# A three-layer attention block whose LayerNorm work, split of maxima and value projection are dealt out anew between the engines

## The chip, the core and the metric

The kernel runs on one core of a Trainium2 chip. The core has five engines, each with its own queue of instructions that runs in order: PE (TensorE, matrix products into PSUM; PEld are its weight loads), DVE (VectorE), ACT (ScalarE), POOL (GpSimd) and SP (SyncE, which here only issues DMAs). Engines wait for one another through semaphores. The metric is the device time of one execution in microseconds, median of several runs.

## The reference

Sixteen batches of 128 tokens with 128 features pass through a cross attention to a context (layer CROSS0), a self attention with gates (SELF1), a second cross attention (CROSS1) and an MLP. All attention has 16 heads of 8 features. Cut to what matters here:

```python
# CROSS0: x_q = x, x_kv = context, both modulated after LayerNorm
xq, xkv = ada_ln(x_q, t_vec, Wss_q), ada_ln(x_kv, t_vec, Wss_kv)
q = xq @ Wq + bq;  k, v = split(xkv @ Wkv + bkv)
attn = softmax(einsum('bqhd,bkhd->bhqk', q, k) / sqrt(8))
x = x + (einsum('bhqk,bkhd->bqhd', attn, v) @ Wp + bp)
# SELF1
q, k, v = split(modulate(ln(x), shift_a, scale_a) @ W_qkv + b_qkv)
x = x + gate_a * (softmax(q k^T * scale) v @ W_proj + b_proj)
# CROSS1
q = ln(x) @ W_qc + b_qc;  k, v = split(ln(context) @ W_kvc + b_kvc)
x = x + (softmax(q k^T * scale) v @ W_cproj + b_cproj)
# MLP
x = x + gate_m * (gelu(modulate(ln(x), shift_m, scale_m) @ W_mlp1 + b_mlp1) @ W_mlp2 + b_mlp2)
```

## The kernel before

A **unit** is one batch in one layer: 48 units, done one after the other. A **group** g is four units; its LayerNorm, transposes and projections are made together: groups 0 to 3 are CROSS0, 4 to 7 SELF1, 8 to 11 CROSS1, and 12 to 15 have only the LayerNorm of the MLP. Everything after a short head runs in **ticks**, from -6 to 56, written out by hand on each engine; tick t finishes unit t and prepares later ones. `front(tick, step)` names the group for which this tick is `step` ticks from its first unit, so a step with its own number falls into every fourth tick. The prediction names the four kinds of tick by what they carry:

- the **norm tick** (t mod 4 = 2): the statistics of x's next group (DVE, `norm_stats`), their inverse root and the column `offset` = -mean x root (POOL, `inverse_root`), and the normalisation of four batches on ACT (`normalise_act`, L717: four instructions that wait for `offset`);
- the **turn tick** (3): PE turns the normalised batches, ACT modulates them;
- the **q tick** (0): q is projected (PE, `project_qk`), its top bf16 part leaves PSUM through ACT (`first_part`, L731), what is left of it through DVE (`leave_rest`, L934);
- the **k tick** (1): the same for k, then the group's values: `project_v` (PE, L482) and `copy_values` (ACT, L741).

An fp32 row of q or k becomes three bf16 parts: the top one as said, and a middle and a low one that POOL splits from the rest (`split_rest`: a cast, L1142, and a subtraction, L1144). SP then moves all parts with DMAs into stacks, six moves for each of q and k (`move_parts`): q's top part in the group's q tick, the middle and low parts of both in the norm tick, and k's top part in the q tick behind that, four ticks ahead of the group's first unit. PE's `scores` of a group's first unit, three units ahead, wait until its stacks have landed.

Each tick t also has the loop of its units, in two halves c = 0 and 1 (eight heads each). For unit t+3: `scores` (PE, L499) into the one pair of banks `score_ps`, the row maximum (DVE, `row_max`, L942); `scores` of a half wait until the maximum before has been taken. `split_max` (POOL, L1129 and L1131) parts that maximum in two bf16 numbers. In the next tick PE turns it (`turn_max`, L508), DVE copies it, and SP moves it into rows of the stack. For unit t: `keyed_scores` (PE, L524) into the one pair `keyed_ps`, the exponential (ACT, `exponentials`, L751), `attend` (PE, L538); the second half of `keyed_scores` waits for the first exponential. For unit t-1: the summed heads leave PSUM (ACT, `copy_summed`, L759), are turned, divided (DVE, L957 and L961), turned back (PE, `turn_attn`, L554), copied (ACT, `copy_attn_t`, L767), and projected in the next tick (PE, `project_out`, L559). All results of PE except scores share a ring of four PSUM banks; `at_tick` lists their order, and `take` waits until the bank's fourth-last use has been read.

The functions that the change touches, as they stand before it:

Of the kernel before, what the change touches and what calls it, by code (L numbers as in the profile page):

```python
# [8 lines left out]
ALU = mybir.AluOpType  # L9
# [15 lines left out]
PER = 4  # L25
GROUPS = UNITS // PER
# [30 lines left out]
def build(nc, x, ctx_1024, cond_1024, L0_xcond_Wq, L0_xcond_bq, L0_xcond_Wkv, L0_xcond_bkv,  # L57
# [12 lines left out]
    with ExitStack() as stack:  # L70
# [89 lines left out]
        stat_step = [sem("x_stat_step"), sem("c_stat_step")]  # L160
        rstd_ready = [sem("x_rstd_ready"), sem("c_rstd_ready")]
        normed_ready = [sem("x_normed_ready"), sem("c_normed_ready")]
        normed_ps = [sem("x_normed_ps"), sem("c_normed_ps")]
        normed_t_ready = [sem("x_normed_t_ready"), sem("c_normed_t_ready")]
        qk_ps, hi_ready, rest_ready, split_ready = sem("qk_ps"), sem("hi_ready"), sem("rest_ready"), sem("split_ready")
# [69 lines left out]
        def at_tick(tick):  # L235

            uses = []
            uses += [("max", tick + 2)] * unit(tick + 2)
            g = front(tick, -8, 1)
            uses += [("norm", g, 1)] * (g is not None and g > 1)  # L240
            uses += [("gate",)] * (tick == 1)
            uses += [("proj", tick - 2)] * unit(tick - 2)
            g = front(tick, -9)
            uses += [("norm", g, 0)] * (g is not None and g > 1)
            g = attention(front(tick, -7))
            uses += [("k", g)] * (g is not None)
            uses += [("out", tick - 1)] * unit(tick - 1)
            uses += [("down", n) for n in range(B // 2) if DOWN_AT[n] == tick]
            g = attention(front(tick, -8))
            uses += [("q", g)] * (g is not None)  # L250
            g = attention(front(tick, -7))
            uses += [("v", g)] * (g is not None)
            uses += [("turn", tick - 1)] * unit(tick - 1)
            uses += [("up", n) for n in range(MLP * B // PER) if UP_AT[n] == tick]
            uses += [("late",)] * (tick == 2)
            uses += [("fold", s) for s in range(LAYERS) if FOLD_AT[s] == tick]
            uses += [("attn", tick)] * unit(tick)
            return uses
# [23 lines left out]
        def norm_input(g, n):  # L282

            b0, b1 = batches(g)
            return (cs, c_stats[:, b0 // 2:b1 // 2, :]) if n else (xs, x_stats)

        def q_in_place(eng, g):
            eng.wait_ge(q_landed[g % STACKS], 16 * MOVES * (g // STACKS + 1))
# [121 lines left out]
        def _(pe):  # L410
# [46 lines left out]
                    pe.matmul(keyed_ps[:, 0, 0:256], ident_b[:, :], ident[:, :].bitcast(BF16), start=True, stop=True)  # L457

            def transpose_normed(g, n):
                pe.wait_ge(normed_ready[n], nth(g, n) + 1)  # L460
                ps = take("norm", g, n)
                for j in range(PER):
                    mm = pe.transpose(ps[:, j * T:(j + 1) * T], normed[:, n, j, :], ident[:, :])  # L463
                mm.then_inc(normed_ps[n], 1)
# [134 lines left out]
            for tick in range(FIRST, LAST):  # L599
# [30 lines left out]
                g = attention(front(tick, -8))  # L630
                if g is not None:
                    project_qk(g, 0)
                g = attention(front(tick, -7))
                if g is not None:
                    project_v(g)
                if unit(tick - 1):
# [16 lines left out]
        def _(act):  # L653
# [54 lines left out]
            def normalise_act(g, n):  # L708

                k, (b0, b1) = nth(g, n), batches(g)  # L710
                src = norm_input(g, n)[0]
                act.wait_ge(neg_mean_ready[n], 2 * (k - 2 + 1))
                if k >= 1:

                    act.wait_ge(normed_ps[n], k)
                for j in range(PER):
                    ins = act.activation(normed[:, n, j, :], src[:, b0 + j, :], ACT.Identity,  # L717
                                         bias=offset[:, n, j:j + 1], scale=rstd[:, n, j:j + 1])
                ins.then_inc(normed_ready[n], 1)
# [83 lines left out]
            for tick in range(FIRST, LAST):  # L803
# [17 lines left out]
                    exponentials(tick, 1)  # L821
                if tick in GELU_AT:
                    activate_hidden(GELU_AT.index(tick))
                g = front(tick, -10)
                if g is not None and g > 1:
                    normalise_act(g, 0)
                g = attention(front(tick, -8))
                if g is not None:
                    first_part(g, 0)
                if unit(tick - 1):  # L830
                    copy_attn_t(tick - 1)
                g = attention(front(tick, -7))
                if g is not None:
                    copy_values(g)
                g = front(tick, -9)
# [10 lines left out]
        def _(dve):  # L846
# [64 lines left out]
            def normalise(g, n):  # L911
                b0, b1 = batches(g)
                src, st = norm_input(g, n)
                dve.wait_ge(rstd_ready[n], nth(g, n) + 1)
                if nth(g, n) >= 1:

                    dve.wait_ge(normed_ps[n], nth(g, n))
                for j in range(PER):
                    ins = dve.tensor_scalar(normed[:, n, j, :], src[:, b0 + j, :], st[:, j // 2, 1 + 3 * (j % 2):2 + 3 * (j % 2)],  # L919
                                            rstd[:, n, j:j + 1], ALU.subtract, ALU.mult)  # L920
                ins.then_inc(normed_ready[n], 1)

            def leave_rest(g, n):

# [118 lines left out]
            for tick in range(FIRST, LAST):  # L1043
# [21 lines left out]
                for n in range(B // 2):  # L1065
                    if ADD_AT[n] == tick:
                        add_mlp(n)
                g = front(tick, -10, 1)
                if g is not None and g > 1:
                    norm_stats(g, 1)  # L1070
# [11 lines left out]
        def _(pool):  # L1082
# [23 lines left out]
            def inverse_root(g, n):  # L1106

                pool.wait_ge(stat_step[n], stat_steps_to(g, n))
                if nth(g, n) >= 1:

                    pool.wait_ge(normed_ready[n], nth(g, n))
                ins = pool.tensor_tensor(rstd[:, n, :], var_eps[:, n, :], minus_half[:, :], ALU.pow)  # L1112
                ins.then_inc(rstd_ready[n], 1)
                if n in ACT_NORMS and g >= 2:
# [16 lines left out]
                pool.tensor_tensor(lo, neg_max[:, u % 2, :, :], hi,  # L1131
                                   ALU.subtract).then_inc(max_split, 1)

            def split_rest(g, n):

                m = 2 * g + n
                pool.wait_ge(rest_ready, m + 1)
                if g >= 2:

                    (q_in_place, k_in_place)[n](pool, g - 2)  # L1140
                done, m = (q0_split, 0) if g == 0 else (split_ready, m - 2)
                pool.tensor_copy(parts[:, g % 2, n, 1, :], rest[:, n, :]).then_inc(done, 1)  # L1142
                pool.wait_ge(done, 2 * m + 1)
                pool.tensor_tensor(parts[:, g % 2, n, 2, :], rest[:, n, :], parts[:, g % 2, n, 1, :],  # L1144
                                   ALU.subtract).then_inc(done, 1)
# [14 lines left out]
            def add_mlp_bias(q):  # L1160
# [6 lines left out]
                                   b_mlp[:, :].unsqueeze(1).broadcast_to([128, PER, H]), ALU.mult).then_inc(gate_b_ready, 1)  # L1167
                pool.wait_ge(gate_b_ready, q + 1)

                pool.wait_ge(normed_ready[0], GROUPS + q + 1)  # L1170
                pool.tensor_tensor(xs[:, PER * q:PER * (q + 1), :], xs[:, PER * q:PER * (q + 1), :],
                                   gate_b[:, :, :], ALU.add).then_inc(x_biased, 1)

# [13 lines left out]
            permute_weights(0)  # L1187
            inverse_root(1, 0)
            inverse_root(1, 1)
            split_rest(0, 0)  # L1190
            for tick in range(FIRST, LAST):
                g = front(tick, -10)
                if g is not None and g > 1:
                    inverse_root(g, 0)
                if unit(tick - 2) and (tick - 2) // B == SELF1:
                    add_gated(tick - 2)
                g = attention(front(tick, -7))
                if g is not None:
                    split_rest(g, 1)
                g = front(tick, -9)  # L1200
                if g is not None and g >= GROUPS:
                    add_mlp_bias(g - GROUPS)
# [1 line left out]
                    permute_weights(1 + (tick - 2) // 2)  # L1204
                if unit(tick + 3):
                    split_max(tick + 3)
                g = front(tick, -10, 1)
                if g is not None and g > 1:
                    inverse_root(g, 1)
# [1 line left out]
                    add_out_bias(tick - 1)  # L1211
                g = attention(front(tick, -8))
                if g is not None:
                    split_rest(g, 0)
                if tick == -5:
                    clear_stack(2)

# [29 lines left out]
```

## Time and profile before

| | us |
|---|---|
| median of 3 runs | 289.35 (287.76 to 292.06) |
| the profiled execution's own time | 290.73 |
| its span, first to last instruction | 288.9 |
| PE busy | 245.2 (85%) |
| PE weight loads busy | 171.5 (59%) |
| DVE busy | 218.6 (76%) |
| ACT busy | 216.0 (75%) |
| POOL busy | 136.2 (47%) |

The mean granted clock of TensorE was 0.982 of full speed. Shares are averages over the whole span; how long a tick lasts is read from the start of its first exponential to that of the next tick's. From tick 17 to tick 36 the four kinds of tick repeat at 4.84 (k), 4.40 (norm), 3.83 to 3.93 (turn) and 4.47 to 4.77 us (q). In a row of a timeline the first two numbers are start and length in us, then come engine, line, operation, what is written and read with its shape, and the count of merged instructions; a bracket gives the engine's idle time before it and who ended that.

### The profile page before, as it was taken

What the parts mean: (1) busy time and instruction counts of PE and PEld (TensorE: products, weight loads), DVE (VectorE), ACT (ScalarE), POOL (GpSimd) and SP (SyncE); (2) the same over time, 40 slices, a digit from 0 to 9 for tenths busy, and PEclk for the clock granted to TensorE, in tenths of its full rate; (3) what the DMA queues carried; (4) which work ended last, traced back from release to release, by engine and by line L of the source; (5) the groups of instructions that cost most, each with busy time, mean ns of one, the idle gap of its engine ahead of it and who ended that gap; (6) DMA issues with size and microseconds to landing.
All of it is one profiled execution on the core that took longest, in us unless ns stands there. A gap on an engine that the chain in (4) does not pass through costs nothing.

```text
span 288.9 us, 10146 instructions
## 1 busy us (share of the span) xinstructions
PE 245.2 (85%) x3817; PEld 171.5 (59%) x3817; DVE 218.6 (76%) x456; ACT 216.0 (75%) x399; POOL 136.2 (47%) x286
## 2 busy tenths in 40 slices
PE   1837668998899888998999899998999798888995
PEld 1523445766667566575666666676666465555865
DVE  7887786997878878888889999898997777312323
ACT  5317277896978869789788887888879688899940
POOL 8350723835446154473765838557276163430500
PEclk9985999999999999999999999999999999999999
DMA  6085975543445435453234423334223200000112
GB/s 199 13 191 139 232 149 146 149 113 90 129 120 145 122 82 133 113 136 85 67 108 106 121 58 84 103 96 115 58 74 100 58 5 6 3 2 0 36 51 60
DMA packets 34223, 27.44 MB, mean 95 GB/s; under 512 B 4904, under 2 KB 33920, under 8 KB 34176
## 3 DMA queue, kind: packets, MB, share of 16 engines
q1 hardware_dynamic: 32678, 25.54, 34.2%
q10 hardware_dynamic: 1498, 1.26, 1.8%
q8 instruction: 31, 0.51, 0.8%
q14 instruction: 16, 0.13, 0.2%
HBM read 6.46 MB, written 1.06 MB: 26 GB/s over the span
## 4 chain that ended last, share of the span: by engine, by line
PE 41%; ACT 20%; DVE 12%; issue 12%; POOL 7%; DMA 4%; SPq 1%; ACTq 1%; POOLq 0%; DVEq 0%
PE all_ps L473 8%; PE all_ps L538 6%; ACT probs L751 6%; ACT normed L717 5%; PE keyed_ps L524 5%; POOL parts L1144 4%; PE score_ps L499 4%; PE all_ps L585 4%; PE all_ps L574 3%; PE all_ps L559 3%; DVE rest L934 3%; DVE neg_max L942 3%; ACT parts L731 2%; DVE normed L919 2%; PE all_ps L463 2%
## 5 line engine op out<-in xcount | busy, mean ns | idle before, releaser
L942 DVE TENSOR_REDUCE neg_max<-score_ps 128x8 f32<-128x1024 f32 x96 | 117.3, 1222 | 19.5 <-PE score_ps L499 18.6
L751 ACT ACTIVATE probs<-keyed_ps 128x1024 f32<-128x1024 f32 x96 | 98.4, 1025 | 21.3 <-PE keyed_ps L524 16.8
L538 PE MATMUL all_ps<-probs,values 128*32 128x128 f32 x1536 | 54.6, 277 | 0.8 <-ACT probs L751 0.5
L538 PEld LDWEIGHTS all_ps<-probs,values 128*32 128x32 f32 x1536 | 37.9, 109 | 17.5 <-issue 8.6
L524 PE MATMUL keyed_ps<-stack_q,stack_k 64*128 64x128 bf16 x768 | 37.9, 217 | 8.0 <-ACT probs L751 6.1
L499 PE MATMUL score_ps<-stack_k,stack_q 62*128 62x128 bf16 x768 | 38.2, 219 | 5.3 <-issue 2.5
L1129 POOL CAST max_parts<-neg_max 128x16 bf16<-128x16 f32 x48 | 9.9, 206 | 65.2 <-DVE neg_max L942 65.2
L524 PEld LDWEIGHTS keyed_ps<-stack_q,stack_k 64*128 64x128 bf16 x768 | 23.5, 94 | 18.7 <-ACT probs L751 14.2
L499 PEld LDWEIGHTS score_ps<-stack_k,stack_q 62*128 62x128 bf16 x768 | 23.9, 95 | 15.8 <-issue 10.4
L1112 POOL TENSOR_TENSOR rstd<-var_eps,minus_half 128x4 f32<-128x4 f32 x24 | 24.4, 1017 | 18.2 <-DVE var_eps L907 18.0
L473 PE MATMUL all_ps<-normed_t,w_qk 128*128 128x512 f32 x48 | 28.9, 696 | 0.0
L1144 POOL TENSOR_TENSOR parts<-rest,parts 128x512 bf16<-128x512 f32 x23 | 26.7, 1161 | 1.8
L1142 POOL CAST parts<-rest 128x512 bf16<-128x512 f32 x23 | 14.1, 611 | 27.8 <-DVE rest L934 27.8
L717 ACT ACTIVATE normed<-xs,offset,rstd 128x128 f32<-128x128 f32 x56 | 22.9, 482 | 4.6 <-POOL offset L1120 4.6
L731 ACT ACTIVATE parts<-all_ps,bcol_p 128x512 bf16<-128x512 f32 x24 | 16.6, 690 | 10.9 <-PE all_ps L473 10.9
L759 ACT ACTIVATE summed<-all_ps 128x256 f32<-128x256 f32 x48 | 18.3, 381 | 8.5 <-PE all_ps L538 8.5
L934 DVE SCALAR_TENSOR_TENSOR rest<-all_ps,bcol_p,parts 128x512 f32<-128x512 f32 x24 | 17.9, 745 | 6.6 <-ACT parts L731 6.6
L463 PE MATMUL all_ps<-ident,normed 128*128 128x128 f32 x96 | 16.7, 303 | 6.6 <-DVE normed L919 5.7
L988 DVE TENSOR_TENSOR xs<-all_ps,x_bias 128x128 f32<-128x128 f32 x32 | 9.1, 284 | 16.0 <-PE all_ps L559 15.8
L703 ACT ACTIVATE normed_t<-all_ps,mod 128x128 f32<-128x128 f32 x44 | 17.1, 469 | 2.2 <-PE all_ps L463 2.2
L549 PE MATMUL all_ps<-ident,summed 128*128 128x128 f32 x96 | 18.4, 273 | 0.1
L554 PE MATMUL all_ps<-ident,attn 128*128 128x128 f32 x48 | 14.7, 306 | 3.9 <-DVE attn L961 3.6
(112 smaller groups left out, 404.0 us busy)
## 6 DMA issues: line engine op xcount, KB each, us to landing
stack_q<-parts SPq DMA_DIRECT2D x72, 128.0 KB, 2.5
stack_k<-parts SPq DMA_DIRECT2D x66, 128.0 KB, 2.9
gate<-gate_d SPq DMA_DIRECT2D x16, 128.0 KB, 3.2
stack_q<-max_rows SPq DMA_DIRECT2D x96, 4.0 KB
xs<-in_x_dram SPq DMA_DIRECT2D x4, 256.0 KB, 3.2
cs<-in_ctx_dram SPq DMA_DIRECT2D x4, 256.0 KB, 4.3
out_dram<-xs SPq DMA_DIRECT2D x8, 128.0 KB, 1.8
stack_k<-parts ACTq DMA_DIRECT2D x6, 128.0 KB, 3.2
```

Source lines behind the costliest of these rows:

```text
L463: mm = pe.transpose(ps[:, j * T:(j + 1) * T], normed[:, n, j, :], ident[:, :])
L473: pe.matmul(take("qk"[n], g), w_qk[:, s, n, :], normed_t[:, src, :, :], start=True, stop=True).then_inc(qk_ps, 1)
L499: mm = pe.matmul(score_ps[:, e, a * T:(a + 1) * T], stack_q[rows, g % STACKS, CP * c + a, cols], stack_k[rows, g % STACKS, CP * c + a, col ...
L524: mm = pe.matmul(keyed_ps[:, e, a * T:(a + 1) * T], stack_k[rows, g % STACKS, CP * c + a, cols], stack_q[rows, g % STACKS, CP * c + a, col ...
L538: mm = pe.matmul(ps[QUAD * a:QUAD * (a + 1), c * T:(c + 1) * T], values[:, u // PER % STACKS, u % PER * PAIRS + CP * c + a, 2 * e:2 * e + ...
L717: ins = act.activation(normed[:, n, j, :], src[:, b0 + j, :], ACT.Identity, bias=offset[:, n, j:j + 1], scale=rstd[:, n, j:j + 1])
L731: act.activation(parts[:, g % 2, n, 0, :], bank("qk"[n], g), ACT.Identity, bias=bcol_p[:, r:r + 1]).then_inc(hi_ready, 1)
L751: act.activation(probs[:, n % 3, :], keyed_ps[:, :, :].rearrange("t e n -> t (e n)"), ACT.Exp, scale=float(D) ** -0.5).then_inc(probs_read ...
L934: dve.scalar_tensor_tensor(out=rest[:, n, :], in0=bank("qk"[n], g), scalar=bcol_p[:, r:r + 1], in1=parts[:, g % 2, n, 0, :], op0=ALU.add, ...
L942: dve.tensor_reduce(neg_max[:, u % 2, :, CP * c:CP * (c + 1)], score_ps[:, :, :].rearrange("t e (a k) -> t e a k", k=T), AX.X, ALU.max, ne ...
L1112: ins = pool.tensor_tensor(rstd[:, n, :], var_eps[:, n, :], minus_half[:, :], ALU.pow)
L1144: pool.tensor_tensor(parts[:, g % 2, n, 2, :], rest[:, n, :], parts[:, g % 2, n, 1, :], ALU.subtract).then_inc(done, 1)
```

## The change

Four things are done. (1) In every norm tick DVE normalises batches 0 and 1 of x's group (`normalise_half`, two instructions, with a new semaphore `x_half_normed`) and ACT batches 2 and 3; whoever reads the normalised batches, or reuses the root that both read, now waits for both (`all_normed`, `inverse_root`). (2) `project_v` and `copy_values` move from the k tick to the norm tick, with the bank's place in the ring. (3) On POOL the split of k's rest is cut in two: the cast stays, the subtraction follows `split_max`. (4) On ACT `first_part(g, 0)` stands ahead of `normalise_act`; the two belong to different kinds of tick, so their order in the queue does not change.

```diff
@@ at_tick @@
             g = attention(front(tick, -8))
             uses += [("q", g)] * (g is not None)
-            g = attention(front(tick, -7))
+            g = attention(front(tick, -6))
             uses += [("v", g)] * (g is not None)
@@ new @@
+        def all_normed(eng, g, n):
+            eng.wait_ge(normed_ready[n], nth(g, n) + 1)
+            if n == 0 and g >= 2:
+                eng.wait_ge(x_half_normed, g - 1)
@@ PE: transpose_normed, and POOL: add_mlp_bias @@
-                pe.wait_ge(normed_ready[n], nth(g, n) + 1)
+                all_normed(pe, g, n)
@@ PE, tick @@
-                g = attention(front(tick, -7))
+                g = attention(front(tick, -6))
                 if g is not None:
                     project_v(g)
@@ ACT: normalise_act @@
-                for j in range(PER):
+                for j in range(PER // 2, PER):
                     ins = act.activation(normed[:, n, j, :], src[:, b0 + j, :], ACT.Identity,
                                          bias=offset[:, n, j:j + 1], scale=rstd[:, n, j:j + 1])
@@ ACT, tick @@
+                g = attention(front(tick, -8))
+                if g is not None:
+                    first_part(g, 0)
                 g = front(tick, -10)
                 if g is not None and g > 1:
                     normalise_act(g, 0)
-                g = attention(front(tick, -8))
-                if g is not None:
-                    first_part(g, 0)
                 if unit(tick - 1):
                     copy_attn_t(tick - 1)
-                g = attention(front(tick, -7))
+                g = attention(front(tick, -6))
                 if g is not None:
                     copy_values(g)
@@ DVE, new @@
+            def normalise_half(g):
+                b0, src, st = batches(g)[0], norm_input(g, 0)[0], norm_input(g, 0)[1]
+                dve.wait_ge(rstd_ready[0], g + 1)
+                dve.wait_ge(normed_ps[0], g)
+                for j in range(PER // 2):
+                    ins = dve.tensor_scalar(normed[:, 0, j, :], src[:, b0 + j, :], st[:, j // 2, 1 + 3 * (j % 2):2 + 3 * (j % 2)],
+                                            rstd[:, 0, j:j + 1], ALU.subtract, ALU.mult)
+                ins.then_inc(x_half_normed, 1)
@@ DVE, tick, behind add_mlp @@
+                g = front(tick, -10)
+                if g is not None and g > 1:
+                    normalise_half(g)
@@ POOL: inverse_root @@
                     pool.wait_ge(normed_ready[n], nth(g, n))
+                    if n == 0 and g >= 3:
+                        pool.wait_ge(x_half_normed, g - 2)
@@ POOL, tick @@
-                g = attention(front(tick, -7))
-                if g is not None:
-                    split_rest(g, 1)
+                g_k = attention(front(tick, -7))
+                if g_k is not None:
+                    split_rest_mid(g_k, 1)
...
                 if unit(tick + 3):
                     split_max(tick + 3)
+                if g_k is not None:
+                    split_rest_low(g_k, 1)
```

How this moves instructions is shown at three places. On ACT, the k tick of tick 25 and the norm tick of tick 26, before and then with the change (`probs` is an exponential, `parts` k's top part, `normed` the normalisation):

```order
L751 ACTIVATE probs<-keyed_ps 128x1024
L767 ACTIVATE attn_t<-all_ps 128x128
L741 ACTIVATE values<-all_ps 128x32x2x8
L759 ACTIVATE summed<-all_ps 128x256
L751 ACTIVATE probs<-keyed_ps 128x1024 x2
L717 ACTIVATE normed<-xs,offset,rstd 128x128 x4
L767 ACTIVATE attn_t<-all_ps 128x128
L759 ACTIVATE summed<-all_ps 128x256
```

```order
L758 ACTIVATE probs<-keyed_ps 128x1024
L774 ACTIVATE attn_t<-all_ps 128x128
L766 ACTIVATE summed<-all_ps 128x256
L758 ACTIVATE probs<-keyed_ps 128x1024 x2
L724 ACTIVATE normed<-xs,offset,rstd 128x128 x2
L774 ACTIVATE attn_t<-all_ps 128x128
L748 ACTIVATE values<-all_ps 128x32x2x8
L766 ACTIVATE summed<-all_ps 128x256
```

Two normalisations have left the norm tick, and the copy of the values has come into it, ahead of `summed`. On PE, from the second scores of the same k tick through the norm tick, before and with the change (`wkvc,normed_t` is `project_v`):

```order
L499 MATMUL score_ps<-stack_k,stack_q 128x128 x8
L482 MATMUL all_ps<-wkvc,normed_t 128x128 x4
L554 MATMUL all_ps<-ident,attn 128x128
L538 MATMUL all_ps<-probs,values 32x128 x16
L499 MATMUL score_ps<-stack_k,stack_q 128x128 x8
L524 MATMUL keyed_ps<-stack_q,stack_k 128x128 x8
L508 MATMUL all_ps<-ident_b,max_parts 128x128
L559 MATMUL all_ps<-wproj,attn_t 128x128
L549 MATMUL all_ps<-ident,summed 128x128 x2
L524 MATMUL keyed_ps<-stack_q,stack_k 128x128 x8
L499 MATMUL score_ps<-stack_k,stack_q 128x128 x8
L554 MATMUL all_ps<-ident,attn 128x128
```

```order
L506 MATMUL score_ps<-stack_k,stack_q 128x128 x8
L561 MATMUL all_ps<-ident,attn 128x128
L545 MATMUL all_ps<-probs,values 32x128 x16
L506 MATMUL score_ps<-stack_k,stack_q 128x128 x8
L531 MATMUL keyed_ps<-stack_q,stack_k 128x128 x8
L515 MATMUL all_ps<-ident_b,max_parts 128x128
L566 MATMUL all_ps<-wproj,attn_t 128x128
L556 MATMUL all_ps<-ident,summed 128x128 x2
L531 MATMUL keyed_ps<-stack_q,stack_k 128x128 x8
L506 MATMUL score_ps<-stack_k,stack_q 128x128 x8
L489 MATMUL all_ps<-wkvc,normed_t 128x128 x4
L561 MATMUL all_ps<-ident,attn 128x128
```

The four value projections go from behind the k tick's second scores to the same place in the norm tick. On POOL, the k tick of tick 13 and the start of tick 14, before and with the change:

```order
L1142 CAST parts<-rest 128x512
L1144 TENSOR_TENSOR parts<-rest,parts 128x512
L1129 CAST max_parts<-neg_max 128x2x8
L1131 TENSOR_TENSOR max_parts<-neg_max,max_parts 128x2x8
L1158 TENSOR_TENSOR x_bias<-xs,b_out 128x128
L1112 TENSOR_TENSOR rstd<-var_eps,minus_half 128x4
L1116 TENSOR_TENSOR neg_mean<-zeros,x_stats 128x4
L1120 TENSOR_TENSOR offset<-neg_mean,rstd 128x4
```

```order
L1165 CAST parts<-rest 128x512
L1150 CAST max_parts<-neg_max 128x2x8
L1152 TENSOR_TENSOR max_parts<-neg_max,max_parts 128x2x8
L1170 TENSOR_TENSOR parts<-rest,parts 128x512
L1184 TENSOR_TENSOR x_bias<-xs,b_out 128x128
L1133 TENSOR_TENSOR rstd<-var_eps,minus_half 128x4
L1137 TENSOR_TENSOR neg_mean<-zeros,x_stats 128x4
L1141 TENSOR_TENSOR offset<-neg_mean,rstd 128x4
```

The two instructions of the maximum pass k's subtraction; what follows keeps its order, so root and offset still come behind all of them. On DVE the two new instructions stand between the second row maximum of the norm tick and what follows it. The queue of SP is unchanged.

## Rows read from the trace of the kernel before

**Rows 1.** The page's chain that ended last, by line, as shares of the span.
```profile
PE all_ps L473 8%; PE all_ps L538 6%; ACT probs L751 6%; ACT normed L717 5%; PE keyed_ps L524 5%; POOL parts L1144 4%; PE score_ps L499 4%; PE all_ps L585 4%; PE all_ps L574 3%; PE all_ps L559 3%; DVE rest L934 3%; DVE neg_max L942 3%; ACT parts L731 2%; DVE normed L919 2%; PE all_ps L463 2%
```

**Rows 2.** Timeline of ACT: first exponentials of ticks 25, 26 and 27.
```profile
156.87 1.03 ACT L751 ACTIVATE probs<-keyed_ps 128x1024 f32<-128x1024 f32 x1
...
161.71 1.03 ACT L751 ACTIVATE probs<-keyed_ps 128x1024 f32<-128x1024 f32 x1
...
166.11 1.02 ACT L751 ACTIVATE probs<-keyed_ps 128x1024 f32<-128x1024 f32 x1
```

**Rows 3.** Timeline of PE and DVE: the end of tick 25, a k tick.
```profile
158.51 0.39 PE L499 MATMUL score_ps<-stack_k,stack_q 62*128 62x128 bf16 x8
...
158.83 1.16 PE L482 MATMUL all_ps<-wkvc,normed_t 128*128 128x128 f32 x8
...
159.55 1.22 DVE L942 TENSOR_REDUCE neg_max<-score_ps 128x8 f32<-128x1024 f32 x1
...
159.82 0.27 PE L554 MATMUL all_ps<-ident,attn 128*128 128x128 f32 x1
...
161.04 0.40 PE L499 MATMUL score_ps<-stack_k,stack_q 62*128 62x128 bf16 x8
```

**Rows 4.** Timeline of PE, ACT and DVE: tick 26, a norm tick.
```profile
162.06 0.23 PE L508 MATMUL all_ps<-ident_b,max_parts 128*128 128x128 bf16 x1 [0.40 <-POOL max_parts L1131]
...
162.78 0.40 PE L524 MATMUL keyed_ps<-stack_q,stack_k 64*128 64x128 bf16 x8
...
163.02 0.39 PE L499 MATMUL score_ps<-stack_k,stack_q 62*128 62x128 bf16 x8
...
164.15 1.63 ACT L717 ACTIVATE normed<-xs,offset,rstd 128x128 f32<-128x128 f32 x4
...
165.35 1.23 DVE L942 TENSOR_REDUCE neg_max<-score_ps 128x8 f32<-128x1024 f32 x1 [0.56 <-PE score_ps L499]
```

**Rows 5.** Timeline of DVE, POOL, ACT and SP: ticks 13 and 14, k and norm tick.
```profile
106.58 1.22 DVE L942 TENSOR_REDUCE neg_max<-score_ps 128x8 f32<-128x1024 f32 x1
...
107.42 1.17 POOL L1144 TENSOR_TENSOR parts<-rest,parts 128x512 bf16<-128x512 f32 x1
...
108.73 1.02 ACT L751 ACTIVATE probs<-keyed_ps 128x1024 f32<-128x1024 f32 x1
...
108.99 0.46 POOL L1158 TENSOR_TENSOR x_bias<-xs,b_out 128x128 f32<-128x128 f32 x1
...
110.53 1.92 SPq L326 DMA_DIRECT2D stack_k<-parts  x3
...
110.75 0.20 POOL L1120 TENSOR_TENSOR offset<-neg_mean,rstd 128x4 f32<-128x4 f32 x1
```

**Rows 6.** Timeline of SP and PE: k's top parts on their way, tick 13's scores.
```profile
97.34 1.89 SPq L326 DMA_DIRECT2D stack_k<-parts  x3
...
103.22 0.40 PE L499 MATMUL score_ps<-stack_k,stack_q 62*128 62x128 bf16 x8 [1.00 <-issue]
```

**Rows 7.** Timeline of PE and ACT: ends of the norm ticks 42 and 46.
```profile
236.96 0.39 PE L524 MATMUL keyed_ps<-stack_q,stack_k 64*128 64x128 bf16 x8
...
237.70 1.03 ACT L751 ACTIVATE probs<-keyed_ps 128x1024 f32<-128x1024 f32 x1
...
256.16 0.40 PE L524 MATMUL keyed_ps<-stack_q,stack_k 64*128 64x128 bf16 x8
...
257.30 1.03 ACT L751 ACTIVATE probs<-keyed_ps 128x1024 f32<-128x1024 f32 x1
```

**Rows 8.** Groups by line: operation x count, busy us, mean ns, idle before.
```profile
L919 DVE TENSOR_SCALAR normed<-cs,c_stats,rstd 128x128 f32<-128x128 f32 x32 | 9.1, 349 | 0.0
...
L741 ACT ACTIVATE values<-all_ps 128x512 f32<-128x512 f32 x12 | 7.1, 593 | 5.6 <-issue 5.4 <-PE all_ps L482 0.2
```

**Rows 9.** Timeline of DVE and POOL in the head of the kernel.
```profile
16.56 2.56 DVE L1019 CAST parts<-rest 128x512 bf16<-128x512 f32 x1
...
17.04 1.81 POOL L1095 MEMSET stack_q<- 128x2048 uint32 x1
```

More of the change, by code:

```diff
@@ L162, in build @@
         normed_ready = [sem("x_normed_ready"), sem("c_normed_ready")]
+        x_half_normed = sem("x_half_normed")
         normed_ps = [sem("x_normed_ps"), sem("c_normed_ps")]
@@ L1132, in split_max, with rest_step, split_rest_mid @@
                                    ALU.subtract).then_inc(max_split, 1)
-            def split_rest(g, n):
+            def rest_step(g, n):
+                return (q0_split, 0) if g == 0 else (split_ready, 2 * g + n - 2)
+            def split_rest_mid(g, n):
                 m = 2 * g + n
@@ L1140, in split_rest, with split_rest_low @@
                     (q_in_place, k_in_place)[n](pool, g - 2)
-                done, m = (q0_split, 0) if g == 0 else (split_ready, m - 2)
-                pool.tensor_copy(parts[:, g % 2, n, 1, :], rest[:, n, :]).then_inc(done, 1)
+                pool.tensor_copy(parts[:, g % 2, n, 1, :], rest[:, n, :]).then_inc(rest_step(g, n)[0], 1)
+            def split_rest_low(g, n):
+                done, m = rest_step(g, n)
                 pool.wait_ge(done, 2 * m + 1)
@@ L1168, in add_mlp_bias @@
                 pool.wait_ge(gate_b_ready, q + 1)
-                pool.wait_ge(normed_ready[0], GROUPS + q + 1)
+                all_normed(pool, GROUPS + q, 0)
                 pool.tensor_tensor(xs[:, PER * q:PER * (q + 1), :], xs[:, PER * q:PER * (q + 1), :],
@@ L1189, in _ @@
             inverse_root(1, 1)
-            split_rest(0, 0)
+            split_rest_mid(0, 0)
+            split_rest_low(0, 0)
             for tick in range(FIRST, LAST):
@@ L1213, in _ @@
                 if g is not None:
-                    split_rest(g, 0)
+                    split_rest_mid(g, 0)
+                    split_rest_low(g, 0)
                 if tick == -5:
```

## The prediction

> **What bounds the kernel now.** I read the chain of waits first. It names no single engine: k's rest on POOL (L1144) holds 4% and the normalisation on ACT (L717) 5% of the span, the two things that the change moves or halves [rows 1]. A share on the chain is not a gain, since the next chain may end a moment earlier, so I went on to the timeline, one kind of tick after the other. The first exponentials of ticks 25, 26 and 27 start at 156.87, 161.71 and 166.11 [rows 2]: the k tick lasts 4.84 us, the norm tick 4.40.
>
> In the k tick PE goes without a pause from the second scores (158.51) over the value projection (158.83) to the next scores at 161.04 [rows 3]: PE ends it. Close behind stands DVE: its second maximum, queued behind k's remainder, runs from 159.55 to 160.77 [rows 3], and the next scores need it, because there is one pair of score banks.
>
> In the norm tick PE idles 0.40 us for the turned maximum [rows 4], which POOL splits only after k's subtraction. But the wait after it is tied: the second keyed scores (162.78) need the first exponential, 161.71 to 162.74 [rows 2, 4]. Then ACT ends the tick: behind the second exponential the four normalisations run from 164.15 to 165.78, and with two short copies behind them the next tick's exponential starts at 166.11 [rows 2, 4].
>
> **The change part by part.** *k's subtraction behind the maximum.* It takes at most 0.40 us of PE's idle time away [rows 4]. The second keyed scores start 0.04 us after the exponential that they need, so by itself this part is worth 0.0. It serves only when the first exponential comes earlier. On SP the moves of k's middle and low parts wait for the subtraction, and all later moves stand behind them. It ended at 108.59 and will end near 109.5 (worked out below); SP, busy until then, issued these moves at 110.53 [rows 5], so 0.9 us later is still in time.
>
> *The value projection leaves the k tick.* PE's place for it is 159.82 - 158.83 = 0.99 us [rows 3]. Gone, PE could reach the next scores at about 160.05, but those wait for DVE's maximum, ended at 160.77, and start at about 160.82: 0.22 us earlier than 161.04. So of 0.99 us 0.22 comes back. The bounds are 0 and 0.99; I take 0.22, because the row that holds it (the maximum) depends on nothing that moves.
>
> *It comes into the norm tick.* There the second scores start 1.31 us after the first exponential (163.02 - 161.71) [rows 2, 4], and from scores over a value projection to the next exponential took 161.71 - 158.51 = 3.20 us in the k tick [rows 2, 3]. So PE needs 4.51 us for the new norm tick, against 4.40: +0.11.
>
> *ACT in the norm tick.* Two normalisations of 1.63/4 = 0.41 us each leave (-0.82) [rows 4]; the copy of the values, 0.59 us [rows 8], comes. From the start of the normalisations to the next exponential it was 166.11 - 164.15 = 1.96 us [rows 2, 4]; it becomes 1.73. They start 164.15 - 161.71 = 2.44 us into the tick, so ACT would need 4.17 us and PE stays the bound, if POOL's offset is there.
>
> *POOL's offset.* Before, k's subtraction filled the time in which POOL waited for the second maximum. Now POOL waits: without the subtraction it could go on at 107.42, but the maximum ends at 107.80 [rows 5]. The block of subtraction and split took 108.99 - 107.42 = 1.57 us [rows 5]; it now begins at about 107.86, ends at 109.43, and root and offset end 0.44 us later, at 111.39 instead of 110.95 [rows 5]. The tick's first exponential, at 108.73 before [rows 5], comes 0.22 earlier, so the offset is there 2.88 us into the tick and ACT would need 2.9 + 1.73 = 4.63 us. This holds for six norm ticks of the cross layers, where the addition L1158 stands ahead of the root; without it (0.46) ACT stays under PE. A further wait, `all_normed` on PE, costs nothing: PE turns the batches a tick later.
>
> *DVE's half.* Two instructions of 0.35 us [rows 8] behind the second maximum of the norm tick. DVE idled 0.56 us there [rows 4], and the scores that end this idle time come later still, since the value projection stands ahead of them. So 0.7 us are covered; were the cover gone, each group would lose up to 0.7. Beside POOL such an instruction can be held up: a DVE cast in the head lasted 2.56 us and ended just behind a POOL memset (18.85) [rows 9]. The Trainium skill ("SBUF - State Buffer", Who interferes with whom) says that DVE and GpSimd have a shared pair of ports that one instruction locks, and that a `tensor_scalar` can be among those that take it; by it the half could be blocked by one POOL addition per instruction, and the sum would be near 290 instead of 288. The 32 of the same kind on DVE took 349 ns in the mean with POOL at work [rows 8]; I take that row.
>
> *Sum per group.* -0.22 (k tick), +0.11 to +0.23 (norm tick), the rest as before: -0.11 to +0.01, ten groups, so about -0.4 us. Groups whose first scores wait for k's top part to land, as in tick 13 (1.00 us, moves issued at 97.34) [rows 6], follow SP's queue, which the change leaves alone: there neither gain nor loss passes.
>
> *Ticks 42 and 46, without projections.* Here only the halving acts. Keyed scores are done at 237.35 and 256.56, the exponentials start at 237.70 and 257.30 [rows 7]; after 0.04 us of signal, 0.31 and 0.70 us are ACT's, both under 0.82. So -1.0 us. For tick 50, the fourth such normalisation without projections, I count nothing.
>
> Sum: -0.4 - 1.0 = -1.4 us. The profiled execution took 290.73 us, 1.38 above the median of 289.35; taken from the median, **about 288.0 us**.
>
> **Rivals.** *A, the forecast:* little moves, 286 to 290. *B, faster:* the maximum is not what holds the k tick once the value projection is gone (POOL hands over earlier, so DVE runs ahead). Then the k tick gives the full 0.99 and pays 0.11: 0.88 x 9 = 7.9, and 1.0 behind it: 280.5 us. For it speaks that both moved things are on the chain [rows 1]; against it that the maximum follows directly on k's remainder in DVE's queue and needs PE's second scores, at 158.90, anyhow [rows 3]. Half of it would be 284.5. *C, slower:* in the norm tick ACT, running in order, stands at its half of the normalisation until POOL's offset comes, and behind it stand the copy of attention, the values, `summed` and the exponential that feeds PE. It decides from an offset that ends later than 4.51 - 1.73 = 2.78 us into the tick; I put it just there. Every 0.1 us beyond costs 1 us in ten groups; 0.7 beyond, the length of DVE's two instructions should they hold POOL up, gives 289.35 + 7 - 1 = 295.4. For it speaks that POOL now waits for the maximum first [rows 5]. *D, nothing:* the two MLP ticks are held by PE after all: 289.4.
>
> **Numbers.** A 0.60, B 0.18, C 0.14, D 0.08. About 2% (5.8 us) is what a measurement of this kernel tells from no change. Of B 0.14 lies beyond it, of C 0.08: faster 0.14, same 0.78, slower 0.08. The range takes in A and D, the weaker half of B and of C: 283.4 to 292.8 us, leaving out about 0.1 on each side.
>
> **What would show it.** Right: k ticks of about 4.6 and norm ticks of 4.5 to 4.65; scores at the k tick's end released by DVE's maximum; no idle time of PE before L508 in the norm tick; a tick 46 shorter by 0.7. Wrong for B: k ticks under 4.2. For C: ACT idle before its half with the offset as releaser, norm ticks over 4.8. DVE's half wrongly costed: DVE rows of it over 0.4 us, or the next maximum starting late behind it. The forecast also falls if the first landing of k's stacks moves.

## The result, and the profile after

The changed kernel takes 299.5 us (median of 4 runs, 296.96 to 300.2); the kernel before took 289.62 beside it. The ratio is 1.032, 95% interval 1.0222 to 1.0418: slower, and outside the forecast range of 283.4 to 292.8. Ratios, here and below, are of means over the executions that did not fall into a slower state of the chip, and so are not quite the quotients of the medians. The profiled execution has a span of 298.4 us, against 288.9 before.

Read from the first exponentials, most of the difference lies in one kind of tick. In us, tick 26 standing for the regular norm ticks:

| | before | forecast | after |
|---|---|---|---|
| k tick 25 | 4.84 | 4.62 | 4.62 |
| norm tick 26 | 4.40 | 4.51 to 4.63 | 5.36 |
| tick 42 | 4.97 | 4.66 | 4.66 |
| tick 46 | 5.54 | 4.84 | 4.83 |

The ten norm ticks from 2 to 38 are together 10.1 us longer, the ten k ticks ahead of them (1 to 37) 2.1 shorter, ticks 42 and 46 together 1.0 shorter; the start up to the first exponential adds 0.9 and the q ticks 1.5. That is 9.4 of the 9.5 us by which the span grew. The last two numbers say little of the change: 1.2 us are tick 0 alone, where the granted clock was 0.57 in this trace, and the start with tick 0 takes between 46.4 and 49.7 us in the ten traces of this case (47.65 before, 49.71 here).

The page of the changed kernel: engines, then the chain by engine and by line.

```profile
PE 246.9 (83%) x3817; PEld 171.5 (57%) x3817; DVE 233.5 (78%) x484; ACT 208.7 (70%) x371; POOL 136.7 (46%) x286
...
PE 46%; DVE 23%; issue 12%; ACT 8%; SPq 5%; DMA 5%; ACTq 0%; DVEq 0%
PE all_ps L545 11%; DVE neg_max L958 9%; PE all_ps L480 8%; PE score_ps L506 5%; PE all_ps L581 4%; PE all_ps L489 4%; PE all_ps L592 4%; PE keyed_ps L531 3%; ACT probs L758 3%; DVE rest L950 3%; ACT parts L738 3%; DVE x_stats L912 3%; DVE normed L926 2%; SPq L333 2%; DMA stack_k<-parts 2%
```

Against [rows 1] the two things that the change worked on, POOL's k rest and ACT's normalisation, no longer stand among its lines, and the row maximum stands there with 9% instead of 3%. PE's waits say the same. The view lists who waited for whom, total us, times, longest; before, then with the change:

```profile
PE score_ps L499 <- DVE neg_max L942: 1.3, 1, 1.3
...
PE score_ps L506 <- DVE neg_max L958: 12.1, 22, 1.3
```

DVE's busy time has grown by 14.9 us (218.6 before), and the half normalisation, 28 instructions in 8.4 us, does not account for that. The groups of DVE by line show what else (operation x count, busy us, mean ns, idle before). The first row is of the kernel before, the others are of the changed one:

```profile
L907 DVE TENSOR_SCALAR var_eps<-x_stats 128x4 f32<-128x4 f32 x16 | 3.8, 238 | 0.5
...
L914 DVE TENSOR_SCALAR var_eps<-x_stats 128x4 f32<-128x4 f32 x16 | 12.3, 770 | 0.5
...
L935 DVE TENSOR_SCALAR normed<-xs,x_stats,rstd 128x128 f32<-128x128 f32 x28 | 8.4, 344 | 0.3 <-POOL rstd L1133 0.2
```

`var_eps` is the last step of `norm_stats`: four columns, variance times a constant plus epsilon. No line of the change touches it; before, the same 16 had a median of 170 ns. The timeline of the changed kernel around the start of tick 26 tells why it lasts longer:

```profile
168.40 0.75 DVE L912 BATCH_NORM_STATS2 x_stats<-xs 128x6 f32<-128x256 f32 x2
...
168.54 0.40 PE L506 MATMUL score_ps<-stack_k,stack_q 62*128 62x128 bf16 x8 [0.36 <-DVE neg_max L958]
...
169.00 1.16 POOL L1170 TENSOR_TENSOR parts<-rest,parts 128x512 bf16<-128x512 f32 x1
...
169.19 1.00 DVE L914 TENSOR_SCALAR var_eps<-x_stats 128x4 f32<-128x4 f32 x1
...
169.21 1.02 ACT L758 ACTIVATE probs<-keyed_ps 128x1024 f32<-128x1024 f32 x1 [0.58 <-PE keyed_ps L531]
...
170.10 1.21 DVE L958 TENSOR_REDUCE neg_max<-score_ps 128x8 f32<-128x1024 f32 x1
...
171.37 0.40 PE L506 MATMUL score_ps<-stack_k,stack_q 62*128 62x128 bf16 x8 [0.68 <-DVE neg_max L958]
...
171.84 0.88 ACT L724 ACTIVATE normed<-xs,offset,rstd 128x128 f32<-128x128 f32 x2
...
174.57 1.02 ACT L758 ACTIVATE probs<-keyed_ps 128x1024 f32<-128x1024 f32 x1
```

POOL's subtraction, now behind the split of the maximum, starts at 169.00 and ends at 170.16. `var_eps` comes at 169.19, inside it, and ends at 170.19, 0.03 us behind it. The maximum stands behind `var_eps` in DVE's queue, and PE's second scores wait for the maximum: they start 2.16 us after the first exponential instead of 1.31. From there to the next exponential it is 3.20 us, as forecast. In the kernel before, the subtraction had only 0.08 us left when `var_eps` came, less than the 0.17 us that `var_eps` takes by itself:

```profile
160.39 1.16 POOL L1144 TENSOR_TENSOR parts<-rest,parts 128x512 bf16<-128x512 f32 x1
...
160.68 0.76 DVE L905 BATCH_NORM_STATS2 x_stats<-xs 128x6 f32<-128x256 f32 x2
...
161.47 0.17 DVE L907 TENSOR_SCALAR var_eps<-x_stats 128x4 f32<-128x4 f32 x1
161.55 1.22 DVE L942 TENSOR_REDUCE neg_max<-score_ps 128x8 f32<-128x1024 f32 x1
```

The subtraction stood beside the statistics then, and these took 0.76 us, as against 0.75 in the changed kernel, where it starts only as they end.

### The profile page after: what moved, and what is told of

The parts are those of the page before. It is cut to its first block, busy times and chain, and to the rows that moved or that the text cites. A ratio compares the mean times of both kernels' runs of the same rounds, so it can differ in the third digit from the quotient of the medians.

```text
span 298.4 us, 10160 instructions
## 1 busy us (share of the span) xinstructions
PE 246.9 (83%) x3817; PEld 171.5 (57%) x3817; DVE 233.5 (78%) x484; ACT 208.7 (70%) x371; POOL 136.7 (46%) x286
## 4 chain that ended last, share of the span: by engine, by line
PE 46%; DVE 23%; issue 12%; ACT 8%; SPq 5%; DMA 5%; ACTq 0%; DVEq 0%
PE all_ps L545 11%; DVE neg_max L958 9%; PE all_ps L480 8%; PE score_ps L506 5%; PE all_ps L581 4%; PE all_ps L489 4%; PE all_ps L592 4%; PE keyed_ps L531 3%; ACT probs L758 3%; DVE rest L950 3%; ACT parts L738 3%; DVE x_stats L912 3%; DVE normed L926 2%; SPq L333 2%; DMA stack_k<-parts 2%
## 5 line engine op out<-in xcount | busy, mean ns | idle before, releaser
L724 ACT ACTIVATE normed<-xs,offset,rstd 128x128 f32<-128x128 f32 x28 | 12.3, 485 | 7.8 <-POOL offset L1141 7.3
```

## The experiments

Theory T: POOL's subtraction holds DVE's `var_eps` up, and through the maximum PE. Its rival R: the norm tick is long because value projection and DVE's half now stand in it. All times below are medians; each ratio is to fresh runs of the kernel before, whose median was 289.55 to 290.87 us, so kernels are best compared by their ratios. S is the split of k's two steps, V the moved value projection, A the halved normalisation.

| kernel | us | ratio (95% interval) | norm tick 26 | k tick 25 |
|---|---|---|---|---|
| changed (A, V, S) | 299.5 | 1.032 (1.022 to 1.042) | 5.36 | 4.62 |
| A, V | 291.71 | 1.0045 (1.0013 to 1.0077) | 4.70 | 4.62 |
| S | 298.06 | 1.028 (1.023 to 1.033) | 4.69 | 4.84 |
| A, V, S, `var_eps` on POOL | 291.81 | 1.0067 (1.0027 to 1.0106) | 4.57 | 4.62 |
| A, V, S, subtraction in halves | 293.2 | 1.0126 (1.0067 to 1.0186) | 4.87 | 4.62 |
| A | 287.09 | 0.9898 (0.9856 to 0.9940) | 3.87 | 4.84 |
| V | 295.58 | 1.0212 (1.0127 to 1.0298) | 5.07 | 4.62 |
| A, V, subtraction behind the offset | 293.35 | 1.016 (1.005 to 1.027) | 4.54 | 4.62 |
| A, V, S, `var_eps` with two tensors | 300.01 | 1.038 (1.027 to 1.049) | 5.36 | 4.62 |

### The subtraction back in its place (A, V)

```diff
                 if g_k is not None:
                     split_rest_mid(g_k, 1)
+                    split_rest_low(g_k, 1)
...
-                if g_k is not None:
-                    split_rest_low(g_k, 1)
```

> The changed kernel with k's subtraction put back directly behind its cast, ahead of the split of the maximum; the halved normalisation and the moved value projection stay. Theory T (in the changed kernel DVE's four-column var_eps, 1.00 us instead of 0.17 in ten norm ticks, waits for the end of POOL's subtraction, which now runs beside it, and the row maximum and PE's second scores come 0.85 us late behind it): var_eps back to 0.17 us, second scores 1.3 us into the norm tick, norm ticks 4.5 us instead of 5.36, k ticks still 4.62, the whole 288 to 291 us. Rival R (the norm tick is long because PE's value projection and DVE's half now stand in it): norm ticks stay over 5.2 us, 298 us or more.

`var_eps` is back at 0.17 us in all ten ticks, and the median falls by 7.8 us, from 299.5 to 291.71 (0.7 above what T gave). In the traces 6.4 us leave the ten norm ticks, and tick 0 is 1.8 shorter, which need not be the stall's. R falls: with the value projection and DVE's half still in it the norm tick is 4.70. T holds for the cause but was 0.2 us short on the tick. The timeline of this kernel, tick 26 (first exponential at 163.71), shows where:

```profile
164.28 0.23 PE L515 MATMUL all_ps<-ident_b,max_parts 128*128 128x128 bf16 x1 [0.60 <-POOL max_parts L1152]
...
165.22 0.39 PE L506 MATMUL score_ps<-stack_k,stack_q 62*128 62x128 bf16 x8
```

The first exponential comes 0.22 us earlier, POOL's split does not, and PE waits 0.60 instead of 0.40 us for it: second scores at 1.51, and 1.51 + 3.20 = 4.71.

### The split alone (S)

The kernel before with POOL's order of the change, nothing else.

> The kernel before with only k's subtraction put behind the split of the maximum; four normalisations on ACT, value projection in the k tick. Theory T: var_eps takes 1.0 us and PE's second scores come about 0.85 us later than before, 2.2 us into the norm tick; with no value projection behind them PE needs 2.16 + 3.20 - 0.99 = 4.37 us, and ACT about 2.6 + 2.0 = 4.6, so the norm tick lengthens by 0.2 only and the whole is 290 to 293 us: the loss of the changed kernel needs the split and the value projection together. Rival R: var_eps 0.17 us, norm tick 4.40, no change. Rival R2 (the stall passes through whole whatever else is in the tick): norm tick 5.2, 298 us.

`var_eps` lasts 0.98 to 1.00 us here too, so neither the half nor the value projection is needed for the stall. Five of the ten norm ticks last 4.59 to 4.69, near the 4.6 of T, but on another path: T had ACT end them, and in tick 26 ACT's normalisation starts 2.44 us into the tick as before, while PE's second scores come at 1.94 instead of 1.31 and PE ends the tick. Tick 2, which carries setup work besides, lasts 5.50. The other four last 5.7 to 6.2, and there the granted clock is low. By stretch, ticks 22 and 26: start and end, length, busy us and instructions of PE, PEld, DVE, ACT and POOL, granted clock, DMA share and GB/s:

```profile
146.30:152.10 5.80, 4.46 (x71) 3.17 (x72) 4.29 (x9) 4.12 (x8) 4.40 (x9) 0.78 0.52 141
165.70:170.40 4.70, 3.36 (x73) 2.36 (x72) 4.11 (x9) 4.04 (x8) 3.72 (x9) 1.00 0.61 168
```

A granted clock of 0.78 means that TensorE was part of the time at 1.2 instead of 2.4 GHz; the 32 instructions of `attend` took 1.78 us in tick 22 and 1.08 in tick 26. The four ticks are together 4.9 us longer than four of 4.69. So the total agrees with rival R2 (298 us) for a reason that neither had. PE's idle gaps ahead of `attend` are nearly the same in both ticks (0.46, 0.47 and 0.42 against 0.47, 0.46 and 0.41 us); what makes one tick lose the clock and the other not stays open.

### `var_eps` on POOL (A, V, S)

DVE leaves the instruction out for x's groups 2 to 15, and POOL does it ahead of the root.

```diff
+                if n == 0 and g >= 2:
+                    pool.wait_ge(stat_step[0], stat_steps_to(g, 0) - 1)
+                    st = norm_input(g, 0)[1]
+                    pool.tensor_scalar(var_eps[:, 0, :]..., st[:, :, 2:6:3],
+                                       1.0 / H, EPS[layer(g)], ALU.mult, ALU.add).then_inc(stat_step[0], 1)
```

> The changed kernel with all three parts, but var_eps of x's groups 2 to 15 computed by POOL itself, behind the subtraction in its queue, so that DVE has nothing of that form beside it. Theory T: the row maximum follows on the statistics, second scores 1.2 us into the norm tick, norm ticks 4.4 to 4.5 us, offset about 0.2 us later than in the changed kernel less the 0.85 that is not lost, 287 to 291 us. Rival (POOL's subtraction slows whatever DVE does beside it): the maximum itself takes over 1.5 us beside the subtraction, norm ticks over 5 us, 297 us or more. Rival C of the prediction (ACT waits for the offset): norm ticks 4.6 to 4.9 with ACT idle until the offset, 291 to 295 us.

All parts of the change are there and the loss is not. The maximum itself, 1.21 us beside the subtraction, is not held up. From the timeline of tick 26 (first exponential at 163.24):

```profile
163.03 1.16 POOL L1179 TENSOR_TENSOR parts<-rest,parts 128x512 bf16<-128x512 f32 x1
163.10 1.21 DVE L962 TENSOR_REDUCE neg_max<-score_ps 128x8 f32<-128x1024 f32 x1
...
164.28 0.19 POOL L1134 TENSOR_SCALAR var_eps<-x_stats 128x4 f32<-128x4 f32 x1
...
166.12 0.88 ACT L724 ACTIVATE normed<-xs,offset,rstd 128x128 f32<-128x128 f32 x2 [0.35 <-POOL offset L1150]
166.16 0.95 DVE L939 TENSOR_SCALAR normed<-xs,x_stats,rstd 128x128 f32<-128x128 f32 x2
```

Norm ticks are 4.56 or 4.57 in four cases and 4.97 or 4.98 in four. ACT now waits for the offset, some 0.35 us in the first four and 0.75 in the others, and in all eight the next exponential comes 0.80 or 0.81 us after ACT's half ends: rival C of the prediction in small. The whole is 291.81 us, just above T's range. DVE's half takes 0.95 us beside POOL's products instead of 0.59. Freed of the stall in this way, the split is worth nothing measurable: 1.0067 here and 1.0045 without it.

### The subtraction as two instructions (A, V, S)

Two of 128x256, one behind the other, in place of one of 128x512.

> The changed kernel with k's subtraction done as two instructions of 256 columns, about 0.6 us each. Theory T, if var_eps has to wait only for the POOL instruction that is running when it comes (0.19 us after the first one's start): var_eps about 0.5 us, norm ticks about 4.9 us, 294 to 296 us. If it has to wait until POOL has no such instruction left: var_eps 1.0 to 1.1 us, norm ticks 5.36, 299 us. Rival R (not the subtraction): no change either, but var_eps not ending with a POOL instruction.

One of the halves takes 0.67 us. `var_eps` takes 0.51 in all ten ticks, and most norm ticks fall from 5.36 to 4.87 or 4.88; the whole, 293.2 us, came out below the 294 to 296 expected. From the timeline of tick 26:

```profile
162.84 1.30 POOL L1175 TENSOR_TENSOR parts<-rest,parts 128x256 bf16<-128x256 f32 x2
163.03 0.51 DVE L914 TENSOR_SCALAR var_eps<-x_stats 128x4 f32<-128x4 f32 x1
...
163.45 1.21 DVE L958 TENSOR_REDUCE neg_max<-score_ps 128x8 f32<-128x1024 f32 x1
```

The first half ends at 162.84 + 0.67 = 163.51, `var_eps` at 163.54: it waits for the one POOL instruction that was running when it came, and no longer.

### The halving alone (A), and the value projection alone (V)

The kernel before with one part each.

> The kernel before with only the halved normalisation: value projection and its copy back in the k tick, k's subtraction directly behind its cast. Theory T (the value projection takes in the norm tick what the halving frees there): k ticks 4.84 us as before; in the norm tick ACT's chain is 0.82 us shorter and PE has nothing new, so it falls from 4.40 to 3.9 to 4.1 us, the length of the turn ticks, and ticks 42 and 46 fall by 0.3 and 0.7 as in the changed kernel: 284 to 286 us. Rival (DVE's half, 0.6 us behind the second maximum, delays the next maximum): norm ticks 4.3 to 4.5, 288 to 290 us.

> The kernel before with only the value projection and its copy moved to the norm tick; four normalisations on ACT, k's subtraction directly behind its cast. Theory T: k ticks 4.62 us (DVE's maximum ends them); in the norm tick the copy, 0.59 us, comes behind four normalisations on ACT, which then needs 2.44 + 1.96 + 0.59 = 5.0 us: norm ticks about 5.0, 292 to 295 us. Rival (the move pays by itself, since PE is relieved where it ended the tick): norm ticks 4.5, 287 to 289 us.

The halving alone is the best version here, about 1% faster than the kernel before: 287.09 us, above the 284 to 286 expected. With no value projection in it the norm tick falls to 3.87, 0.53 less than before. Its norm ticks with 42 and 46 give 5.3 us, of which 3.2 show in the span. Part of the rest comes back where first scores wait for k's top part, as in [rows 6]; so q tick 8, which grows from 4.50 to 5.48. The last of the three moves landed at 85.70, just ahead of the scores. From its timeline:

```profile
85.79 0.40 PE L506 MATMUL score_ps<-stack_k,stack_q 62*128 62x128 bf16 x8 [0.89 <-issue]
```

The value projection alone costs what ACT's chain said, 5.07 in the norm tick: it gives 0.22 us in the k tick and takes 0.67. The whole, 295.58 us, lies just above the 292 to 295 expected. With the halving beside it, it takes 4.70 - 3.87 = 0.83.

### The subtraction behind the offset (A, V)

The subtraction moves into the norm tick, behind root and offset.

> The changed kernel with k's subtraction put one place further back on POOL: behind the root and the offset of x's next group, so that it starts about 2 us into the norm tick, when DVE takes maxima and works from PSUM. Halving, moved value projection and the early split of the maximum stay. Theory T: var_eps 0.17 us, second scores 1.3 us into the norm tick, norm ticks 4.5 us, 0.2 below those of the kernel with the subtraction ahead of the split (4.70), because PE no longer waits 0.60 us for the turned maximum; k's middle and low parts are moved about 2 us later on SP, and if that makes first scores late, some q ticks are longer by up to 1 us: 288 to 292 us. Rival (DVE's half, tensor_scalar too, is now held up by the subtraction): DVE's half over 0.8 us, norm ticks 4.9 or more.

`var_eps` is at 0.17 to 0.30, and eight of the ten norm ticks are at 4.54 to 4.66, as T had it (ticks 2 and 6 last 5.46 and 4.89). But the whole is 293.35 us, just above its range: the ten q ticks from 0 to 36 are together 2.9 us longer than before. In tick 12, 6.29 instead of 5.54, the scores wait 1.75 us for k's top part, which landed at 105.32, 0.09 us ahead of them. That the late middle and low parts held it back on SP is not shown: tick 12 lasts 6.00 with the halving alone, where they are not late.

The rival's stall is real, but it rarely comes about. In the ten ticks the subtraction is over before DVE's half begins. Ahead of tick 0 the two met once, and one instruction of the half lasted 0.88 us instead of 0.34, ending 0.09 behind the subtraction. In tick 2 and in ticks 18 to 30 one lasts 0.51 to 0.53, beside POOL instructions of 0.4 to 0.5 us. With halving and value projection in place, the subtraction gains against the kernel before at none of the three places tried: ahead of the split, behind it, or last.

### Another kind of instruction for `var_eps` (A, V, S)

```diff
-                stat(n, dve.tensor_scalar(var_eps..., st[:, :, 2:6:3], 1.0 / H, EPS[s], ALU.mult, ALU.add))
+                stat(n, dve.scalar_tensor_tensor(var_eps..., st[:, :, 2:6:3], 1.0 / H, eps_row..., ALU.mult, ALU.add))
```

> The changed kernel with all three parts, where var_eps of x's groups 2 to 15 is another kind of DVE instruction at the same place: scalar_tensor_tensor, which reads a small table of epsilons from SBUF as a second tensor, instead of tensor_scalar with two constants. What is told apart is whether the stall hangs on the kind tensor_scalar. If it does: about 0.2 us, norm ticks 4.5 us, 290 to 292 us. If an instruction with two inputs in SBUF has to wait beside POOL's subtraction too: about 1.0 us, norm ticks 5.36, 298 to 300 us.

The stall stays. The whole, 300.01 us, includes two norm ticks, 10 and 22, that lost the clock as some did with the split alone (granted clock 0.75, 6.89 and 6.90 us). From the timeline of tick 26:

```profile
169.82 1.16 POOL L1180 TENSOR_TENSOR parts<-rest,parts 128x512 bf16<-128x512 f32 x1
170.01 0.99 DVE L919 SCALAR_TENSOR_TENSOR var_eps<-x_stats,eps_row 128x4 f32<-128x4 f32 x1
170.92 1.21 DVE L966 TENSOR_REDUCE neg_max<-score_ps 128x8 f32<-128x1024 f32 x1
```

Both kinds wait, `tensor_scalar` and the one with two tensors in SBUF; the statistics, and the maximum (which reads PSUM), beside the same subtraction, don't. What the two engines contend for no run here shows. The Trainium skill ("SBUF — State Buffer", Who interferes with whom) gives a reason: DVE and GpSimd share a pair of ports, a `tensor_scalar` can be among those that take it, an instruction with two SBUF inputs contends with GpSimd's reads, a `tensor_reduce` never does, and whoever comes second waits for the whole instruction of the first. These runs agree: 1.00 us for the `tensor_scalar`, 0.99 for the instruction with two inputs, 1.21 for the maximum, each begun behind the subtraction.

## Why the prediction was wrong

**The step that failed** is the first of its part by part: "k's subtraction behind the maximum ... by itself this part is worth 0.0". It asked who waits for the subtraction (SP) and who for the maximum (PE), and not what DVE does while POOL subtracts. Started 0.21 us ahead of the first exponential instead of 1.32, the subtraction left the statistics, which bear it, for `var_eps`, which doesn't. PE's second scores come 0.85 us later in nine of the ten norm ticks and 0.60 later in tick 38, some 8 us in all, against the 9.9 lost. With the subtraction put back they come 0.65 us earlier again, and the median falls by 7.8.

**A rule was put to the wrong instruction.** What the prediction took from the Trainium skill ("SBUF — State Buffer", Who interferes with whom), that a `tensor_scalar` on DVE can be blocked by a POOL instruction, it weighed for DVE's half alone and then set aside for the row that read 349 ns with POOL at work. The half did take 0.59 us for its two, covered, as forecast. But that mean hid its cases: of the 32, the two that came when a POOL addition had 0.4 us left to run lasted 0.48 us, the others 0.34, and none had met the subtraction of 1.16 us. And a row that showed the price stood there: a DVE cast that ended 0.27 us behind a POOL memset, after 2.56 us [rows 9]. The question should have been put to every DVE instruction near the moved one.

**What the terms were worth without the stall.** The forecast norm tick (second scores at 1.31, 4.51 to 4.63 us) holds where `var_eps` is free and the maximum is split early: 1.34 to 1.46, and 4.54 to 4.66 in eight of ten ticks, with the subtraction last. It needs the early split. With the subtraction ahead of it (A, V) the first exponential comes 0.22 us earlier and POOL's split does not follow, so the scores come at 1.51 and the tick lasts 4.70. That the split serves only then is what the prediction said. What it did not see is that each of the orders tried on POOL costs something else: a `var_eps` that is held, an offset that comes late, or a split that does. None of them reached the -1.4 us forecast; without the early split the change costs a little (1.0045).

**What held.** The k tick gives 0.22 us and not 0.99: its last scores are released by the maximum, the row at 168.54 shows it, as forecast. From the second scores to the next exponential it is 3.20 us. Ticks 42 and 46 lose 0.31 and 0.71 (0.31 and 0.70 forecast). POOL's offset: in the ticks with the addition ahead of the root (2, 6, 10, 14 and 34) it is there 2.85 us into the tick (2.88 forecast). ACT waits 0.35 us for it there, and the norm ticks last over 4.8: both signs that the prediction had named for rival C. But ACT's half is done by 3.77 and PE ends these ticks at 5.36 or later, so C's price was not paid; a wait is a sign of the cause only where it ends last. Of the rivals none was what happened; C had the sign and the place (the split, the norm tick), not the mechanism.

**Where the gain went.** The halving by itself gives 0.53 us in each norm tick, and the prediction used its room up before looking at it: the value projection, moved for 0.22, fills the norm tick with 0.83.

## What to carry to other kernels

When an instruction of POOL is moved, list what DVE runs beside it at the new place as well as who waits for it: an unchanged four-column instruction cost 0.83 us more, five times its own length, because a POOL instruction had started 0.19 us ahead of it. Look at the mean of every group, also of those that the change doesn't touch; here one line (770 ns against 238) pointed to the cause. And try the parts of a change apart: one of three gained 1%, the three together lost 3%.

## What the runs showed that was not expected

- The length of the holdup follows the POOL instruction that runs when DVE's comes: 1.00 us beside one of 1.16, 0.51 beside one of 0.67, each ending 0.03 us behind it. Cutting the holder in two took over half of the stall away (0.34 us left of 0.83) without a change of order.
- With the same stall the granted clock fell in some norm ticks and not in others: in four of ten with the split alone (0.75 to 0.79, 5.7 to 6.2 us instead of 4.69), in two of ten with the two-tensor `var_eps` (0.75, 6.9 instead of 5.36), in none of ten in the changed kernel. A tick that lost it was 1.0 to 1.5 us longer; with the split alone that is 4.9 of the 8.2 us by which the ten norm ticks grew. Which ticks lose the clock stays open.
